# Waits on an engine's own semaphore become pipeline drains, in a four-layer graph network on one core

### Which function is being tuned?

```python
x = _layernorm(x + _L0_gnn_ref(...))   # two graph convolutions and a projection
x = _layernorm(x + _L1_gnn_ref(...))   # edge MLP, scalar and vector messages by src
x = _layernorm(x + _L2_gnn_ref(...))   # attention with 8 heads, softmax by dst
x = _layernorm(x + _L3_gnn_ref(...))   # normalised sum over the edges, by src

# layer 0, one convolution
norm = edge_weight * rsqrt(deg_out[src] * deg_in[dst] + 1e-12)
agg  = segment_sum((x @ W)[src] * norm[:, None], dst)
# layer 1
m0a = wA * es * sh0;  m0b = wD * einsum('eud,ed->eu', ev, sh1) / sqrt(3)
m1a = wB[:, :, None] * es[:, :, None] * sh1[:, None, :];  m1b = wC[:, :, None] * ev * sh0[:, :, None]
ns, nv = segment_sum([m0a, m0b], src), segment_sum([m1a, m1b], src)
# layer 2
alpha = leaky_relu(h_src . a_src + h_dst . a_dst + sum(relu(edge_attr @ edge_W.T + edge_b) * h_dst))
out = segment_sum(h_src * softmax_by_dst(alpha), dst)
# layer 3
out = (segment_sum(scaled[col], row) + scaled) * dinv[:, None]
```

### What does the change do?

Two helpers, `then_v` and `then_a`, made an engine wait for the instruction just issued, by a semaphore of its own; they now issue a drain of the engine's pipeline. In the loops over chunks, waits on counts that VectorE itself raised become drains: ahead of the accumulation in four stages (`added`), in the first stage's picks, and in the logits. There the products get a third slot, so that the wait of a product for the reduction ahead of it is dropped, and a drain stands ahead of each reduction. The waits for other engines stay. The accumulation of the attention sums keeps its semaphore.

```diff
         def then_v(ins):
-            ins.then_inc(v_step.s, 1)
-            v_step.over(1)
-            v.wait_ge(v_step.s, v_step.n(0))
+            v.drain()
         def then_a(ins):
-            ins.then_inc(a_step.s, 1)
-            a_step.over(1)
-            a.wait_ge(a_step.s, a_step.n(0))
+            a.drain()
...
                     if c % 8 == 0:
-                        v.wait_ge(hot_made.s, hot_made.n(i + 1))
-                        if i >= 1:
-                            v.wait_ge(din_picked.s, din_picked.n(i))
+                        v.drain()
...
                     if c % 8 == 7:
                         then_v(ins)
-                        v.tensor_reduce(din_e, picked, AX.X, ALU.add).then_inc(din_picked.s, 1)
-                        v.wait_ge(din_picked.s, din_picked.n(i + 1))
+                        then_v(v.tensor_reduce(din_e, picked, AX.X, ALU.add))
...
                     v.wait_ge(summed.s, summed.n(c + 1))
                     if u >= 1:
-                        v.wait_ge(added.s, added.n(u))
+                        v.drain()
                     here = acc[:, bass.ds(blk.at(u) * 512, 512)]
                     v.tensor_tensor(here, here, ps[6 + u % 2], ALU.add).then_inc(added.s, 1)
...
-                    if c >= 2:
-                        v.wait_ge(reduced_heads.s, reduced_heads.n(c - 1))
-                    v.tensor_tensor(prod2[:, c % 2, :], hd[:, 0:D], enc[:, c % 3, :], ALU.mult
+                    v.tensor_tensor(prod3[:, c % 3, :], hd[:, 0:D], enc[:, c % 3, :], ALU.mult
                                     ).then_inc(made_heads.s, 1)
...
                 if 0 <= c < NCD:
-                    v.wait_ge(made_heads.s, made_heads.n(c + 1))
-                    if c >= 32 and c % 16 == 0:
-                        v.wait_ge(logits_kept.s, logits_kept.n(c // 16 - 1))
-                    v.tensor_reduce(reds[:, c % 32, :], prod2[:, c % 2, :].rearrange("p (h d) -> p h d", h=H), AX.X,
-                                    ALU.add).then_inc(reduced_heads.s, 1)
+                    v.drain()
+                    v.tensor_reduce(reds[:, c % 32, :], prod3[:, c % 3, :].rearrange("p (h d) -> p h d", h=H), AX.X,
+                                    ALU.add)
...
                         if i >= 1:
-                            v.wait_ge(maxed.s, maxed.n(2 * i))
+                            v.drain()
```

More of the change, by code:

```diff
@@ L168, in by_rank @@
             return table[0:rows_in].rearrange("(p c) r -> p (c r)", p=P)
-        v_step, a_step = signal("vector_step"), signal("scalar_step")
         def then_v(ins):
-            ins.then_inc(v_step.s, 1)
-            v_step.over(1)
-            v.wait_ge(v_step.s, v_step.n(0))
+            v.drain()
         def then_a(ins):
-            ins.then_inc(a_step.s, 1)
-            a_step.over(1)
-            a.wait_ge(a_step.s, a_step.n(0))
+            a.drain()
         met = signal("engines_met")
@@ L604, in prepare_vector @@
             bucket_numbers(NB, JS, number_s, ends_s, bucket_i).then_inc(numbers_ready.s, 1)
-            v.wait_ge(numbers_ready.s, 1)
+            v.drain()
             bucket_numbers(NB, JD, number_d, ends_d, block_i).then_inc(numbers_ready.s, 1)
-            v.wait_ge(numbers_ready.s, 2)
+            v.drain()
             v.tensor_copy(deg_d[:, NB:2 * NB], nodes)
@@ L863, in program @@
         x_zeroed, x_in, rec_in = signal("x_zeroed"), signal("x_in"), signal("rec_in")
-        hot_made, din_picked, normed = signal("hot_made"), signal("din_picked"), signal("normed")
+        hot_made, normed = signal("hot_made"), signal("normed")
         norm_squared, norm_rooted = signal("norm_squared"), signal("norm_rooted")
@@ L1004, in first_vector @@
                     if c >= 1:
-                        v.wait_ge(added.s, added.n(c))
+                        v.drain()
                     here = acc[:, bass.ds(blk1.at(c) * D, D)]
@@ L1584, in program @@
         o = R3 * TW
-        prod2 = cut(ring, o, 2 * D, 2, D)
-        o += 2 * D
+        prod3 = cut(ring, o, 3 * D, 3, D)
+        o += 3 * D
         reds = cut(ring, o, 32 * H, 32, H)
@@ L1606, in program @@
         hots_made, heads_done, enc_done = again(mixed, NCS), again(dotted, NCS), again(reduced, NCS)
-        made_heads, added_logits, reduced_heads = again(scaled_y, NCS), again(mids_v, NUS), again(mids_g, NUS)
+        made_heads, added_logits = again(scaled_y, NCS), again(mids_v, NUS)
         logits_kept, logits_turned, turns_made = again(rec_turned, NG), again(rec_kept, NG), again(first_done, NG)
@@ L1778, in logits_vector @@
                         r0 = 16 * (i % 2)
-                        v.wait_ge(reduced_heads.s, reduced_heads.n(end + 1))
-                        v.wait_ge(added_logits.s, added_logits.n(end + 1))
+                        v.drain()
                         then_v(v.tensor_tensor(here, here, reds[:, r0:r0 + parts // H, :], ALU.add))
@@ L1787, in logits_vector @@
                         if i >= 1:
-                            v.wait_ge(maxed.s, maxed.n(2 * i))
+                            v.drain()
                         v.tensor_tensor_scan(forth[0:parts, :], turns[0:parts, i % 2, 0:P], ps[5][0:parts, 0:P], -BIG,
                                              ALU.add, ALU.max).then_inc(maxed.s, 1)
-                        v.wait_ge(maxed.s, maxed.n(2 * i + 1))
+                        v.drain()
                         if i >= 2:
```

### What does the profiler show before the change?

One profiled execution on the slowest core, in us unless ns is written; L12 is line 12 of the kernel. 1 busy time (PEld: TensorE's weight loads), 2 busy tenths in 40 slices (PEclk: granted clock), 3 DMA queues, 4 the chain that ended last, 5 costly groups with the idle time before them and its releaser, 6 DMA issues. The chain is left out here.

```text
span 9168.2 us, 113673 instructions
## 1 busy us (share of the span) xinstructions
PE 6570.2 (72%) x25911; PEld 3657.3 (40%) x25911; DVE 6022.3 (66%) x19329; ACT 2964.7 (32%) x9449; POOL 5801.9 (63%) x6086
## 2 busy tenths in 40 slices
PE   3888887881355557888867777756777688678885
PEld 3777774440344434333432121243333334333332
DVE  9999990000677775555559999957777799833334
ACT  1111226771122220000047777733333266400000
POOL 1777777777577775777538888806777500067775
PEclk9777778995677776666669999977666699865655
DMA  3222324551433343333335555617888656433334
GB/s 113 85 85 85 105 91 147 170 171 41 133 101 102 102 99 94 105 105 105 70 124 172 172 173 171 169 23 208 244 243 243 170 164 175 118 104 105 105 105 87
DMA packets 790810, 1188.79 MB, mean 130 GB/s; under 512 B 162029, under 2 KB 633523, under 8 KB 777229
## 3 DMA queue, kind: packets, MB, share of 16 engines
q0 software_dynamic: 246400, 552.44, 23.5%
q1 hardware_dynamic: 543757, 629.10, 21.5%
HBM read 923.59 MB, written 257.40 MB: 129 GB/s over the span
## 5 line engine op out<-in xcount | busy, mean ns | idle before, releaser
L1071 POOL DMA_INDIRECT ring<-scaled_table,idx_s x832 | 789.0, 948 | 1027.7 <-DVEq L188 774.4
L1323 PE MATMUL bank<-ring,wts 128*128 128x512 f32 x1664 | 946.7, 655 | 362.2 <-DVE acc L1310 210.8
L307 POOL DMA_INDIRECT rec_s<-acc,big x784 | 828.3, 1057 | 438.9 <-issue 256.6
L1652 POOL DMA_INDIRECT ring<-att_table,rec_d_sb x808 | 778.5, 963 | 480.0 <-DVEq L188 227.7
L1245 POOL DMA_INDIRECT ring<-y_table,idx_s x832 | 812.6, 977 | 410.3 <-DVEq L188 196.8
L951 POOL DMA_INDIRECT big<-x_table,rec_d_sb x808 | 838.0, 1037 | 301.9 <-issue 171.3
L1997 PE MATMUL bank<-ring 128*128 128x256 f32 x1664 | 867.1, 634 | 204.1 <-DMA ring<-scaled_table,idx_s 96.0
L1098 PE MATMUL bank<-ring 128*128 128x256 f32 x1616 | 860.2, 644 | 176.0 <-DMA ring<-h_table,rec_d_sb 133.9
L1033 PE MATMUL bank<-big,ring 128*128 128x256 f32 x1616 | 594.1, 545 | 530.8 <-issue 481.0
L1071 POOL DMA_INDIRECT ring<-h_table,rec_d_sb x808 | 766.4, 949 | 307.4 <-issue 188.4
L307 POOL DMA_INDIRECT rec_d<-x_res,big x784 | 763.8, 974 | 258.6 <-issue 257.1
(11 more groups left out here) (316 smaller groups left out, 13081.3 us busy)
## 6 DMA issues: line engine op xcount, KB each, us to landing
weights_dram<-acc SPq DMA_DIRECT2D x104, 1024.0 KB, 4.6
ring<-weights_dram SPq DMA_DIRECT2D x832, 128.0 KB, 2.3
rows_spill<-ring SPq DMA_DIRECT2D x808, 128.0 KB
big<-rows_spill SPq DMA_DIRECT2D x808, 128.0 KB, 2.2
ring<-key_dram SPq DMA_DIRECT2D x98, 1024.0 KB
big<-dl_dram SPq DMA_DIRECT2D x50, 512.0 KB, 6.5
ring<-y_table,idx_s POOLq DMA_INDIRECT x832
ring<-scaled_table,idx_s POOLq DMA_INDIRECT x832
```

The costliest lines, as they stand in the source:

```text
L307: g.indirect_dma_start(out=table, out_offset=bass.IndirectOffsetOnAxis(ap=row_of[k][:, j:j + 1], axis=0), in_=stage[:, j, :], in_offset=No ...
L1071: g.indirect_dma_start(out=slot[:, c % ring_len, :], out_offset=None, in_=table, in_offset=bass.IndirectOffsetOnAxis(ap=index(c), axis=0)) ...
L1323: pe.matmul(ps[6 + u % 2], oh1[c // 4 % 2][:, c % 4, :], mid[:, c % 2, 0:512], start=(c % GS == 0), stop=(c % GS == GS - 1)).then_inc(summ ...
L1652: g.indirect_dma_start(out=ag[:, n % R3, :], out_offset=None, in_=att_table, in_offset=bass.IndirectOffsetOnAxis(ap=recd3i[:, n, D_IDX:D_I ...
```

### How fast was the old version?

| | us |
|---|---|
| median of 3 runs | 9237.36 (9192.48 to 9240.62) |
| the profiled execution: time | 9170.08 |
| its span | 9168.2 |
| TensorE busy | 6570.2 (72%) |
| VectorE busy | 6022.3 (66%) |
| GpSimd busy | 5801.9 (63%) |
| ScalarE busy | 2964.7 (32%) |

### Faster or slower?

The kernel now needs 1.8% more time.

The changed kernel takes 9404.17 us (median of 10; 9352.6 to 9415.75) against 9236.4 us of the kernel before in the same comparison: ratio 1.0182, 95% interval 1.0159 to 1.0206. It is slower by 168 us, and the time lies above the range that was forecast.

The account below looks back on a forecast made before the run. Only the third stage was taken as bound by VectorE where the change acts; its drains (50 to 81 us) and small chains (0 to 20 us) gave +60 us in the middle on 9237 us, forecast 9295 us, range 9215 to 9365 us.

Parts of the forecast that it names:

- The third stage: Third stage, ahead of VectorE's accumulation: each drain adds 0.13 to 0.21 us, times 385, 50 to 81 us on the cycle-closing path.
- The first stage: First graph-convolution stage: gathers by GpSimd set the pace and VectorE has room, so drains are absorbed, at no cost.
- The small chains: Normalisations and table stages: some 270 links with nothing beside them change by at most 0.08 us each, 0 to 20 us more.
- The way to the other side: Logits stage gives back all 72.0 us GpSimd waited for VectorE, drains at cheapest: 9215 us; faster by over 0.5%: 0.09.
- the prediction's main line: Logits stage: gathers by GpSimd set the pace and VectorE has room, so the drains there are absorbed.

### Why was the prediction wrong?

**The main cause.** Slower was right; the size was not. The change cost 168 us (1.82%), and the loss is gone when two sites get their semaphore back: the wait ahead of VectorE's accumulation in the first stage (808 chunks) and in the third (416 units of two chunks). With only the third put back on its semaphore the stage took 1274.2 instead of 1373.3 us; with only the first put back its loop took 1047.6 instead of 1168.4 us; with both put back the kernel took 0.9967 of the time before (0.9944 to 0.999). The semaphore named the addition before, which had ended before the product that stands between the two did: 2.3 us ahead of the next addition in the third stage, and 0.20 us ahead of the product's end in the first. So the work for the next addition's address ran while the product ran, and the addition started 0.27 us after the start of a product of 0.35 us in the third stage, and 0.03 us after the product's end in the first. A drain waits for that product, whose result the addition does not use, and keeps the sequencer until it has ended; the address work comes behind it, and the addition started 0.19 and 0.18 us after the product's end.

The Trainium skill, page "VectorE: DVE Perf Modes", section "The DRAIN you can't avoid", reports that a chain of copies took the same time with a semaphore after each as with one at the end, and adds that a next instruction that is not held starts earlier than the moment when the pipeline is empty. The trace of the third stage agrees with the second half: behind a semaphore that was already up, the addition overlapped the product by 0.08 us, and the explicit drain took that away.

**The third stage: mechanism right, term too small.** The prediction reasoned that TensorE waits for this addition before each unit, so that each delay lies on the path that closes the cycle. That held: TensorE's wait for it grew from 210.8 to 362.3 us. The term was 0.13 to 0.21 us a unit, 50 to 81 us; measured were 0.28 us from start to start and 98 us of the stage. The cost behind a drain had been read from one drain whose next instruction has a constant address (0.12 us, the dearest case) and from a semaphore's wait (0.04 us, the cheapest). This addition takes its block from a register, and the address arithmetic, hidden under the product before, now comes behind the drain: 0.067 us of register operations and the steps around them. With blocks fixed when the kernel is built, the gap behind the product fell from 0.19 to 0.09 us. So the 0.28 us are about 0.08 us of overlap lost, 0.09 of drain and sending, and 0.10 of address work in the open (medians over the units).

**The first stage: the step that failed.** The prediction said that gathers by GpSimd set the pace in the two graph convolutions and that VectorE had room, so the drains would be absorbed and stood at nothing in its sum. In the second of them that held (1018.6 to 1018.0 us). In the first only half of it did: before, GpSimd's gathers stood 0.305 us apart throughout the loop and set the pace, but the room was smaller than what the drains took, and the loop grew by 89 us. Each addition came 0.47 instead of 0.31 us after the instruction ahead of it:

```profile
2440.20 0.28 DVE L982 TENSOR_TENSOR ring<-ring,acc 128x128 f32<-128x128 f32 x1
2440.51 0.42 DVE L1007 TENSOR_TENSOR acc<-acc,bank 128x256 f32 x1
```

```profile
2905.00 0.28 DVE L975 TENSOR_TENSOR ring<-ring,acc 128x128 f32<-128x128 f32 x1
2905.47 0.42 DVE L999 TENSOR_TENSOR acc<-acc,bank 128x256 f32 x1 [0.18 <-issue]
```

The first fence is of before, the second of after. Eight of these make 1.26 us in a batch of eight chunks, and the batch's median went from 10.73 to 11.59 us. The prediction put no number on the room. VectorE's busy share, 806 of 1079 us in this loop, would suggest 273 us; it leaves out 100 loads of 16 block numbers, 1.10 us each, and the waits of the chain of the picks, the steps that read out each edge's destination degree once in a batch. The only wait for a gather on VectorE was 130 us in the whole loop:

```profile
L991 DVE TENSOR_TENSOR small<-big,small 128x8 f32<-128x8 f32 x101 | 16.9, 167 | 130.3 <-DMA big<-x_table,rec_d_sb 130.0
```

```profile
L983 DVE TENSOR_TENSOR small<-big,small 128x8 f32<-128x8 f32 x101 | 16.9, 167 | 44.0 <-issue 44.0
```

Before, then after. With the drains that wait is gone altogether: VectorE now comes later than the gathers, and GpSimd waits for it through the ring of slots: its gaps between gathers exceed 0.305 us by 84 us in all, nearly the whole loss of 89 us. The room was 1.3 us a batch, and the drains of the additions and of the picks' chain together used up more than that. With the drains of the picks' chain alone VectorE's wait for the gathers was already down to 3.1 us, without a longer loop; the additions' 1.26 us a batch came on top. By these figures either would have fitted into the room by itself, the additions' barely; that is an estimate, as the additions' drains were not run without the others.

**What the drains gave back.** With the additions of both stages on semaphores, putting the picks' chain back from drains to semaphores as well lengthened the first loop from 1047.6 to 1075.5 us. The prediction did not have this gain of 28 us. The traces show where it lies, in GpSimd, which sets the pace in both runs: the 99 gathers that run across the end of VectorE's one-hot comparison and the start of its reduction took 1.63 us each on average with semaphores in the picks' chain and 1.34 us with drains, 28 us in all, and the 690 others 0.95 us in both. Why those gathers become shorter was not isolated. In the changed kernel itself they took 1.62 us, so the gain is not in it: it is there only once the additions are back on semaphores.

**The small chains.** 0 to 20 us more were forecast. A link costs 0.04 us more (0.08 instead of 0.04 us between copy and subtraction), and the conversion of the attention's 25 blocks went from 49.6 to 55.5 us, about 0.06 us for each of the four drains in a block. The preparation has 814 of these drains, which GpSimd's scatters hide; its end did not come later but 23 us earlier, of which 14 us also lie between two executions of the kernel before. Whether the rest is the drains' was not shown.

**The way to the other side.** The logits stage was to give back up to 72.0 us that GpSimd waited for VectorE. There was almost nothing to give back: the 72.0 us are 222 times 0.32 us, and GpSimd left 0.305 us between any two gathers there, also where nothing is named that it waited for:

```profile
POOL ring L1652 <- issue: 178.1, 584, 0.3
```

Only two of the 807 gaps were longer, by 6.3 us together. The row is 64.4 us after, and the loop takes 1022.8 against 1020.5 us: GpSimd's gathers set its pace before and after, and what the drains cost VectorE is absorbed, as the prediction's main line had it. There the drain stands ahead of an instruction with a constant address and leaves 0.09 us:

```profile
6697.95 0.17 DVE L1754 TENSOR_TENSOR acc<-bank,ring 128x8 f32<-128x8 f32 x1 [1.99 <-DMA ring<-att_table,rec_d_sb]
6698.21 0.42 DVE L1759 TENSOR_REDUCE ring<-ring 128x8 f32<-128x256 f32 x1
```

Over the 808 reductions the idle time ahead of them was 75.8 us, 0.094 us each.

### What carries over to other kernels?

A semaphore wait names one result, and where that result was there already the wait took 0.02 us under the instruction that was still running; a drain waited for everything that VectorE had begun, until 0.03 to 0.05 us after the last product's end, and held the sequencer meanwhile. Use a drain only where the result needed is that of the instruction just issued; where another instruction lies between, as in an accumulation once per chunk, keep the semaphore. Before calling an engine's delay absorbed, read its waits in that loop and count its register loads and address work, not its busy share. Before calling a row a wait, compare its mean with the gap that the engine leaves anyway: the 74.7 and 72.0 us that GpSimd seemed to wait in two loops were nearly all its usual 0.305 us between gathers.

### What did the runs show of the hardware?

Work for an instruction's register address does not show in busy times but takes the engine's time once nothing hides it: about 0.10 us an addition here. A load of 16 registers took 1.10 us of VectorE's sequencer, 256 times in the kernel before, 283 us in all. The granted TensorE clock of one and the same short stage was 1.00 in one execution and 0.50 in another of the same kernel, 69 against 129 us; one profile of each kernel would have put those 57 us down to the change.
